# Values' bias copied to its bank by ScalarE, a bank each for the second layer's queries, keys and values, and all orders of work laid anew

### Which function is being tuned?

```python
def _att_layer(h, mask, wv, bv, wk, bk, wq, bq):
    v = jnp.tanh(h @ wv + bv)
    q = jnp.tanh(h @ wq + bq)
    k = jnp.tanh(h @ wk + bk)
    scores = jnp.einsum('bnd,bmd->bnm', q, k)
    att = jax.nn.softmax(scores * mask - NEG * (1.0 - mask), axis=2)
    return jnp.einsum('bnm,bmd->bnd', att, v)
h1 = jnp.tanh(x @ enc_w + enc_b)
h2 = _att_layer(h1, mask, a1_wv, a1_bv, a1_wk, a1_bk, a1_wq, a1_bq)
h3 = _att_layer(h2, mask, a2_wv, a2_bv, a2_wk, a2_bk, a2_wq, a2_bq)
```

### What does the change do?

ScalarE now writes the values' bias into `qkv_ps` with a copy of the broadcast bias row (`lay_bias`), for layer 1 after the keys' tanh and for layer 2 after layer 1's values; the bias matmul, its rows, its selecting matrix and their preparation on VectorE and GpSimd are gone. In the second layer queries go to `turn_ps[1]` and keys to `score_ps[1]`, values stay in `qkv_ps`. All lists of steps are new, and the oldest age in the repeated round is 3 instead of 4. The diff, with the lists of the other engines, `HEAD` and `TAIL` left out:

```diff
@@ -30,7 +30,7 @@
 SLOTS = 3
 HEAD_ROUNDS = 3
 TAIL_ROUNDS = 5
-LAST_AGE = 4
+LAST_AGE = 3
...
@@ -41,29 +41,29 @@
 
 ORDER = {
     "tensor": """
-        scores0.2-2 turn_a0-0 turn_a1-0 scores1.2-2 queries.1-1 scores2.2-2 turn_a2-0 turn0.2-2
-        turn_a3-0 scores3.2-2 keys.1-1 turn1.2-2 cheb_ht-0 last_prop-3 values.1-1 cheb_weights-0
-        last_fold-3 turn2.2-2 scores0.1-1 cheb_prop3-0 turn3.2-2 scores1.1-1 cheb_fold3-0
-        spread_inv.2-2 attend.2-2 cheb_prop2-0 scores2.1-1 turn0.1-1 cheb_fold2-0 mlp1-2
-        turn1.1-1 scores3.1-1 mlp2-2 cheb_prop1-0 mlp3-2 turn2.1-1 turn3.1-1 cheb_fold1-0
-        spread_inv.1-1 attend.1-1 gcn_prop-2 queries.2-1 gcn_fold-2 enc_ht-0 keys.2-1 encode-0
-        values.2-1""".split(),
+        cheb_fold1-1 spread_inv.1-2 attend.1-2 gcn_prop-3 queries.2-2 keys.2-2 gcn_fold-3
+        enc_ht-1 values.2-2 encode-1 scores0.2-2 scores1.2-2 turn_a0-0 queries.1-1 scores2.2-2
+        turn_a1-0 turn_a2-0 turn0.2-2 keys.1-1 scores3.2-2 turn_a3-0 cheb_ht-0 turn1.2-2
+        last_prop-3 values.1-1 cheb_weights-0 turn2.2-2 last_fold-3 scores0.1-1 cheb_prop3-0
+        turn3.2-2 scores1.1-1 cheb_fold3-0 spread_inv.2-2 attend.2-2 cheb_prop2-0 scores2.1-1
+        turn0.1-1 cheb_fold2-0 mlp1-2 turn1.1-1 scores3.1-1 mlp2-2 cheb_prop1-0 mlp3-2 turn2.1-1
+        turn3.1-1""".split(),
...
@@ -417,6 +432,11 @@
 
         def first(g):
             return g.n == 0
+
+        def qkv_bank(a, k):
+
+
+            return (turn_ps[1] if k == 2 else score_ps[1] if k == 1 else qkv_ps) if a else qkv_ps
 
         def wait_rows(eng, g, i):
...
@@ -539,10 +557,7 @@
             gp.memset(ones_bf[:], 1.0).then_inc(consts_done, 1)
             gp.memset(ones_row[:], 1.0).then_inc(consts_done, 1)
             gp.memset(nhalf[:], -0.5).then_inc(consts_done, 1)
-            gp.memset(pick_bf[:], 0.0).then_inc(consts_done, 1)
-            for a in range(2):
-                gp.memset(bv_rows[a][:], 0.0).then_inc(consts_done, 1)
-            pool.wait_ge(consts_done, 7)
+            pool.wait_ge(consts_done, 4)
             gp.affine_select(out=ident[:], in_=ident[:], compare_op=ALU.not_equal, fill=1.0, base=0,
                              pattern=[[-1, P]], channel_multiplier=1).then_inc(consts_done, 1)
 
@@ -716,12 +731,19 @@
                 sc.activation(h1_t[:], pre_ps[:, 1, :], ACT.Tanh, bias=enc_bs[:])\
                     .then_inc(h1_done, 1)
 
+            def lay_bias(g, a, after):
+
+                act.wait_ge(qkv_done, after)
+                sc.activation(qkv_ps[:].rearrange("p (i h) -> p i h", h=H),
+                              bv_f[a][:].unsqueeze(1).to_broadcast([P, RB, H]), ACT.Copy)\
+                    .then_inc(bias_laid, 1)
+
             def take(g, a, k, whole, high, bias):
 
                 for n, to in enumerate((high[a], whole)):
                     if n and follows(g, a):
                         act.wait_ge(qkv_split, 4 * g.n + 2 * a + k - 1)
-                    sc.activation(to[:], qkv_ps[:], ACT.Tanh, **bias).then_inc(qkv_done, 1)
+                    sc.activation(to[:], qkv_bank(a, 2 - k)[:], ACT.Tanh, **bias).then_inc(qkv_done, 1)
 
             def queries(g, a):
                 if first(g) and a == 0:
@@ -732,10 +754,14 @@
             def keys(g, a):
                 act.wait_ge(qk_ready, 4 * g.n + 2 * a + 2)
                 take(g, a, 1, k_t, k_hi, {"bias": kq_bs[a][1][:]})
+                if a == 0:
+                    lay_bias(g, 0, 10 * g.n + 4)
 
             def values(g, a):
                 act.wait_ge(v_ready, 2 * g.n + a + 1)
                 sc.activation(v_n[a][:], qkv_ps[:], ACT.Tanh).then_inc(qkv_done, 1)
+                if a == 0:
+                    lay_bias(g, 1, 10 * g.n + 5)
 
             def exponent(i):
                 def f(g, a):
...
@@ -1228,24 +1231,22 @@
                     pe.wait_ge(h1_done, g.n + 1)
                 else:
                     pe.wait_ge(attended, 2 * g.n + 1)
-                if follows(g, a):
-
-                    pe.wait_ge(qkv_done, 10 * g.n + 5 * a)
-                te.matmul(qkv_ps[:], att_ws[a][2][:], source(g, a)[:], start=True, stop=True)\
+                if follows(g) and a == 0:
+
+                    pe.wait_ge(qkv_done, 10 * g.n)
+                te.matmul(qkv_bank(a, 2)[:], att_ws[a][2][:], source(g, a)[:], start=True, stop=True)\
                     .then_inc(qk_ready, 1)
 
             def keys(g, a):
-                pe.wait_ge(qkv_done, 10 * g.n + 5 * a + 2)
-                te.matmul(qkv_ps[:], att_ws[a][1][:], source(g, a)[:], start=True, stop=True)\
+                pe.wait_ge(attended if a else qkv_done, 2 * g.n + 1 if a else 10 * g.n + 2)
+                te.matmul(qkv_bank(a, 1)[:], att_ws[a][1][:], source(g, a)[:], start=True, stop=True)\
                     .then_inc(qk_ready, 1)
 
             def values(g, a):
-                if first(g):
-                    pe.wait_ge(bias_rows, 3 + (a + 1) * (3 + 2 + RB - 1))
-                pe.wait_ge(qkv_done, 10 * g.n + 5 * a + 4)
-                te.matmul(qkv_ps[:], pick_bf[:, :],
-                          bv_rows[a][:].rearrange("p i h -> p (i h)"), start=True, stop=False,
-                          skip_group_check=True)
+
+                pe.wait_ge(bias_laid, 2 * g.n + a + 1)
+                if a:
+                    pe.wait_ge(attended, 2 * g.n + 1)
                 for i in range(RB):
                     mm = te.matmul(qkv_ps[:, i * P:(i + 1) * P],
                                    source(g, a)[:, i * P:(i + 1) * P], att_ws[a][0][:],
@@ -1262,6 +1263,9 @@
                 part = slice(i * P, (i + 1) * P)
                 if i == 0:
                     pe.wait_ge(qkv_done, 10 * g.n + 5 * a + 3)
+                if i == 1 and a:
+
+                    pe.wait_ge(qkv_done, 10 * g.n + 9)
                 te.matmul(score_ps[i % 2][:], q_hi[a][:, part], k_hi[a][:], start=True, stop=False)
                 if i == 0:
                     pe.wait_ge(qkv_split, 4 * g.n + 2 * a + 2)
```

More of the change, by code:

```diff
@@ L50 @@
-        values.2-1""".split(),
-    "scalar": """
[L52 to L57, removed]
@@ L58 @@
-    "vector": """
[L59 to L63, removed]
+        cheb_fold1-1 spread_inv.1-2 attend.1-2 gcn_prop-3 queries.2-2 keys.2-2 gcn_fold-3
@@ new lines @@
+    "scalar": """
+        exp2.1-2 mlp1-3 copy_pt1.1-2 mlp2-3 row_sum0-0 exp3.1-2 cheb_copy1-1 copy_pt2.1-2
+        copy_pt3.1-2 copy_inv.1-2 row_sum1-0 gcn_copy-3 queries.2-2 keys.2-2 enc_ht-1 row_sum2-0
+        row_sum3-0 values.2-2 encode-1 copy_at0-0 exp0.2-2 queries.1-1 copy_at1-0 copy_at2-0
+        exp1.2-2 keys.1-1 copy_pt0.2-2 copy_at3-0 cheb_ht-0 exp2.2-2 copy_pt1.2-2 last_copy-3
+        exp3.2-2 copy_pt2.2-2 cheb_copy3-0 copy_pt3.2-2 exp0.1-1 copy_inv.2-2 cheb_copy2-0
+        exp1.1-1 values.1-1 copy_pt0.1-1""".split(),
@@ L64 @@
+    "vector": """
+        cheb_fold2-1 mask3.1-2 invert.1-2 mlp3-3 stats_gcn-3 cheb_fold1-1 norm_gcn-3 stats_enc-1
+        attend.1-2 norm_enc-1 stats_cheb-0 gcn_fold-3 enc_ht-1 stats_last-3 mask0.2-2
+        norm_cheb-0 split_at0-0 mask1.2-2 split_at1-0 split_at2-0 norm_last-3 mask2.2-2
+        split_at3-0 cheb_ht-0 mask3.2-2 cheb_weights-0 invert.2-2 last_fold-3 mask0.1-1
+        cheb_fold3-0 mask1.1-1 attend.2-2 mask2.1-1""".split(),
     "gpsimd": """
-        norm_last-4 add_mlp_bias-3 roots-1 cheb_u3-1 split_qk.1-2 mask_bias-2 more_roots-1
@@ L66 @@
-        cheb_f0-1 norm_gcn-3 add_cheb_bias-0 norm_enc-1 split_qk.2-2 norm_cheb-0""".split(),
+        norm_enc-1 split_qk.2-2 norm_cheb-0 add_mlp_bias-2 norm_last-3 roots-0 split_qk.1-1
+        add_cheb_bias-0 cheb_u3-0 mask_bias-1 more_roots-0 cheb_f0-0 norm_gcn-2""".split(),
 }
@@ L73 @@
         cheb_fold3-0 cheb_prop2-0 cheb_fold2-0 cheb_prop1-0 cheb_fold1-0 enc_ht-0 encode-0
[L74 to L83, removed]
+        turn_a0-1 queries.1-0 turn_a1-1 turn_a2-1 turn_a3-1 cheb_ht-1 keys.1-0 cheb_weights-1
@@ new lines @@
+        scores0.1-0 cheb_prop3-1 scores1.1-0 cheb_fold3-1 scores2.1-0 turn0.1-0 values.1-0
+        cheb_prop2-1 cheb_fold2-1 scores3.1-0 turn1.1-0 cheb_prop1-1 turn2.1-0 cheb_fold1-1
+        turn3.1-0 spread_inv.1-0 attend.1-0 queries.2-0 keys.2-0 values.2-0 enc_ht-1 encode-1
+        scores0.2-0 scores1.2-0 turn_a0-2 turn_a1-2 queries.1-1 scores2.2-0 scores3.2-0
+        turn_a2-2 turn0.2-0 keys.1-1 turn1.2-0 turn_a3-2 cheb_ht-2 values.1-1 scores0.1-1
+        scores1.1-1 cheb_weights-2 turn2.2-0 turn3.2-0 cheb_prop3-2 spread_inv.2-0 attend.2-0
@@ L84 @@
+        cheb_fold3-2 scores2.1-1 mlp1-0 cheb_prop2-2 turn0.1-1 cheb_fold2-2 scores3.1-1
+        turn1.1-1 mlp2-0 cheb_prop1-2 mlp3-0 turn2.1-1 turn3.1-1""".split(),
     "scalar": """
         row_sum0-0 row_sum1-0 row_sum2-0 row_sum3-0 cheb_ht-0 copy_at0-0 copy_at1-0 copy_at2-0
-        copy_at3-0 cheb_copy3-0 row_sum0-1 row_sum1-1 row_sum2-1 cheb_copy2-0 cheb_copy1-0
-        enc_ht-0 row_sum3-1 encode-0 copy_at0-1 queries.1-0 copy_at1-1 copy_at2-1 keys.1-0
```

(106 more changed lines are left out.)

### What does the profiler show before the change?

One profiled execution on the slowest core, in us unless ns is written; L12 is line 12 of the kernel. 1 busy time (PEld: TensorE's weight loads), 2 busy tenths in 40 slices (PEclk: granted clock), 3 DMA queues, 4 the chain that ended last, 5 costly groups with the idle time before them and its releaser, 6 DMA issues.

```text
span 784.7 us, 11493 instructions
## 1 busy us (share of the span) xinstructions
PE 726.3 (93%) x3675; PEld 514.7 (66%) x3711; DVE 594.1 (76%) x1706; ACT 428.7 (55%) x901; POOL 349.4 (45%) x476
## 2 busy tenths in 40 slices
PE   8788999999999999999999999999999999999886
PEld 4366767667675766757676766767676676766663
DVE  3576769787888878788887978878797877876443
ACT  3264747475555747565564846456474645546440
POOL 6152627272543716264462726346272625524301
PEclk9998999999999999999999999999999999999999
DMA  6100200303012030202102030201203020000000
GB/s 179 57 2 0 61 14 4 92 0 82 14 30 66 8 88 1 82 14 64 32 11 84 1 82 14 81 14 22 75 0 95 1 82 15 20 15 21 1 8 7
DMA packets 37388, 30.17 MB, mean 38 GB/s; under 512 B 24016, under 2 KB 25552, under 8 KB 37328
## 3 DMA queue, kind: packets, MB, share of 16 engines
q1 hardware_dynamic: 36336, 29.20, 13.9%
q10 hardware_dynamic: 992, 0.23, 0.1%
HBM read 27.27 MB, written 2.15 MB: 37 GB/s over the span
## 4 chain that ended last, share of the span: by engine, by line
PE 55%; DVE 31%; issue 6%; POOL 4%; ACT 2%; DMA 1%; POOLq 0%; SPq 0%; ACTq 0%; DVEq 0%
PE pre_ps L1160 10%; PE turn_ps L1317 6%; PE post_ps L1160 5%; PE qkv_ps L1250 4%; PE turn_ps L1283 4%; PE score_ps L1268 3%; DVE score_ps L967 3%; PE score_ps L1269 2%; DVE at_lo L875 2%; PE score_ps L1265 2%; DVE u_pair_post L889 2%; DVE x L1024 2%; DVE u_pair_post L887 2%; PE pre_ps L1148 2%; POOL rstd_pre L552 2%
## 5 line engine op out<-in xcount | busy, mean ns | idle before, releaser
L747 ACT ACTIVATE negz<-negz,negmax 128x512 f32<-128x512 f32 x128 | 92.4, 722 | 104.8 <-DVE negmax L975 104.7
L967 DVE TENSOR_TENSOR score_ps<-score_ps,a_nat 128x512 f32<-128x512 f32 x128 | 88.7, 693 | 35.2 <-PE score_ps L1269 34.7
L1317 PE MATMUL turn_ps<-pt,v_n 128*128 128x512 f32 x224 | 102.9, 602 | 4.2 <-ACT pt L754 4.2
L975 DVE CUSTOM_DVE_ANT_0 negz<-score_ps,gate 128x512 f32<-128x512 f32 x128 | 88.5, 692 | 5.0 <-POOL gate L627 0.6
L1160 PE MATMUL pre_ps<-at_hi,u_pair_pre 128*128 128x512 f32 x192 | 86.9, 453 | 2.0 <-DVE u_pair_pre L889 2.0
L552 POOL TENSOR_TENSOR rstd_post<-vareps_post,nhalf 128x4 f32<-128x4 f32 x32 | 32.7, 1023 | 114.0 <-DVE vareps_post L851 113.9
L754 ACT ACTIVATE pt<-turn_ps 128x512 f32<-128x512 f32 x128 | 74.4, 595 | 12.5 <-PE turn_ps L1283 12.5
L619 POOL TENSOR_TENSOR tmp<-e 128x256 f32<-128x256 f32 x16 | 13.5, 846 | 149.6 <-DVE c L935 149.6
L1160 PE MATMUL pre_ps<-at_lo,u_pair_pre 128*128 128x512 f32 x192 | 75.8, 395 | 0.0
L1283 PEld LDWEIGHTS turn_ps<-ident,negz 128*128 128x128 f32 x512 | 61.2, 142 | 21.6 <-issue 16.2
L1283 PE MATMUL turn_ps<-ident,negz 128*128 128x128 f32 x512 | 74.4, 273 | 0.5 <-DVE h_t L993 0.5
(11 more groups left out here) (168 smaller groups left out, 1767.8 us busy)
## 6 DMA issues: line engine op xcount, KB each, us to landing
a_nat<-in_adj SPq DMA_DIRECT2D x15, 1024.0 KB, 5.7
inv_row<-inv_d SPq DMA_DIRECT2D x28, 256.0 KB, 3.7
x_in<-in_x SPq DMA_DIRECT2D x16, 128.0 KB, 2.3
out<-x_out SPq DMA_DIRECT2D x16, 128.0 KB, 2.5
a_nat<-in_adj SPq DMA_DIRECT2D x4, 256.0 KB, 4.6
inv_d<-inv_total SPq DMA_DIRECT2D x28, 2.0 KB, 2.2
cheb_ws<-in_L_gnn_weight ACTq DMA_DIRECT2D x2, 64.0 KB, 3.6
att_w<-in_L_gnn_a_wv SPq DMA_DIRECT2D x2, 64.0 KB, 3.8
```

Of the source, the lines that this page charges most:

```text
L747: sc.activation(probs[:, i, :], negz[:, i, :], ACT.Exp, bias=negmax[:, i:i + 1], scale=-1.0, accum_out=total[:, i:i + 1]).then_inc(probs_d ...
L967: ve.tensor_tensor(score_ps[i % 2][:], score_ps[i % 2][:], a_nat[s][:, i, :], ALU.mult)\
L975: ve.tensor_tensor_reduce(negz[:, i, :], score_ps[i % 2][:], gate[:, i, :], -1.0, 3.0e38, ALU.add, ALU.min, negmax[:, i:i + 1]).then_inc(b ...
L1317: mm = te.matmul(turn_ps[0][:], v_n[a][:, j * P:(j + 1) * P], pt[:, j, :], start=(j == 0), stop=(j == RB - 1))
```

### How fast was the old version?

| what | value |
|---|---|
| time, median of 3 runs | 786.78 us (786.37 to 787.41) |
| profiled execution, its own time | 786.54 us |
| span of the profiled execution | 784.7 us |
| granted clock of TensorE, mean over the span | 0.995 |
| TensorE matmul busy | 726.3 us, 3675 instructions |
| VectorE busy | 594.1 us, 1706 instructions |
| ScalarE busy | 428.7 us, 901 instructions |
| GpSimd busy | 349.4 us, 476 instructions |

### Faster or slower?

New time over old: 0.9687, so faster.

The changed kernel takes 761.32 us (median of 4, 759.73 to 764.33) against 786.63 us (median of 4): ratio 0.9687, 95% interval 0.9664 to 0.9709. It is 25.3 us faster; 11.0 us were forecast, with a range whose low end was 767 us.

A forecast was written before the change was run, and what follows sets the result against it. The prediction took TensorE, busy 93% of the span, to bound the kernel: 786.8 less 7.4 us for bias matmuls and 3.6 us for waits gives 775.8 us, range 767 to 784, with ScalarE's copies hidden.

The forecast's parts named there:

- TensorE sets the time: Whole kernel: TensorE is busy 93% of the span, against 55% for ScalarE and 76% for VectorE.
- Nothing hides that: TensorE's stream: each of 32 bias matmuls costs about 0.23 us, unhidden, so removing them saves 7.4 us.
- Most of the wait for h_t stays: TensorE before encoding: values fill part of the wait; 0.4 to 0.5 us a graph, half counted, 3 to 4 us.
- The other orders count nothing: Head and tail: their changed orders were counted as nothing, plus or minus 3 us.
- The copies cost ScalarE 19 us, hidden: ScalarE: 32 added copies at 0.586 us, 19 us, hide in other work between keys and values; 45% idle.
- The forecast's way to the slower side: Copies delay exponents and probability copies TensorE awaits, 0.6 us twice a graph, 19 us, ending at 798 us; slower 0.07.

### Why was the prediction wrong?

The main cause of the 25.3 us is the new lists of steps, which the separate banks make possible. With all lists put back to the old ones, bias copy and banks kept, the kernel took 779.64 us against 761.32: the lists bring 18.3 us and copy and banks together 7.0 us. Of the 18.3 us, one block of the repeated round carries 10.8: keys right behind the second layer's queries, and the values ahead of the encoder. With that block alone in its old order the kernel took 772.15 us. With one bank again under the new lists it took 799.21 us. The bias copy is not needed for the gain: with the bias matmul back, new lists and banks kept, the kernel took 762.43 us.

The forecast was 7.4 us for the bias matmuls, 3.6 us for the waits and nothing for the rest, 11.0 us in all. Measured by taking back first the block, then all other lists, then copy and banks, the block is worth 10.8 us, the other lists 7.5 us, and copy and banks 7.0 us. The shares depend on that order: the same block put alone into the old lists brought 3.3 us.

- **TensorE sets the time.** Right: busy 93% before, 94% after, and each change of the round was a change in its waits or its stream.
- **"Nothing hides that": each bias matmul costs TensorE 0.23 us, 7.4 us in all.** The size of the matmul was right, and with old lists and separate banks copying the bias instead gave 7.0 us. That these are the matmuls' and not the banks' is read from the starts (0.23 us less at each of the two places, 0.46 us a round); the banks with the bias matmul and the old lists were not run. The Trainium skill, "TensorE: Matmul & The Clock Gate", section Back-to-back issue gap, gives about 0.216 us for an isolated matmul of 512 columns and about 0.131 us for a sustained stream; the starts here, in a stream, give 0.23 us and do not bear the second figure out. But it is no gain of its own. Moved to ScalarE with nothing else changed, the kernel took 786.93 us, since in one shared bank the copy waits for the keys' tanh and the values wait for the copy. And with the matmul put back under the new lists it took 762.43 us, as good as the changed kernel, since it hides in two waits of TensorE for h_t's low part, which VectorE makes (the split of h_t). The step failed, "nothing hides that": the same term is worth 7 us or nothing, depending on whether a wait stands right behind it.
- **Most of the wait for h_t stays, and half of 0.4 to 0.5 us a graph is to be counted, 3 to 4 us.** TensorE waits in each round for the low part of h_t, the encoder's input. The mechanism (values placed ahead of the encoder fill that wait) was right and the size was wrong. The forecast had the stretch from the second layer's queries to the end of values and encoder 0.7 us shorter, since ScalarE first computes four tanh results and the encoder would come later. It did not: the encoder started 4.78 to 4.80 us after the queries with the old block and with the new one, and the stretch became 1.04 us shorter (6.40 to 5.36 us). So the values' 0.8 us went into the wait in full, and the block brought 0.90 us a round, over twelve repeated rounds 10.8 us. Halving it because the other orders are new too had no ground in a row; a gain partly taken back is what happened (0.58 us a round, a new wait of 0.36 us) when the block alone stood in the old lists, but the lists as a whole avoid it.
- **The other orders count nothing.** This was as large a miss: with all new lists except the block the kernel took 772.15 us, with all old ones 779.64, 7.5 us more. TensorE also waited twice a round for the pair of high and low parts that VectorE makes for the graph convolution and the last propagation, `u_pair_post` (0.28 and 0.18 us), 8.0 us over 30 waits before, and that was left out of the sum. With the new lists except the block these waits are gone from the round, which is 0.51 us shorter than with the old lists; over twelve rounds that is 6.1 of the 7.5 us. Which entries of the lists do it was not tried.
- **The copies cost ScalarE 19 us, hidden.** They took 32 times 0.60 us and were nearly hidden: the round is 0.16 us longer with them than with the bias matmuls. The forecast's way to the slower side, copies that delay what TensorE awaits, is what the copy alone showed (786.93 us), at a size that cancelled the gain and did not exceed it.

Why does the encoder start at a fixed distance from the queries? GpSimd and VectorE before, from their timelines (`q_lo` and `k_lo` are the low parts of queries and keys, which GpSimd subtracts; `x` is the graph convolution's sum on VectorE):

```profile
433.16 1.27 POOL L633 TENSOR_TENSOR q_lo<-q_t,q_hi 128x512 fp32r<-128x512 f32 x1 [2.04 <-ACT q_t L724]
```

```profile
433.39 1.31 DVE L1024 SCALAR_TENSOR_TENSOR x<-s,x 128x256 f32<-128x256 f32 x1
434.74 0.69 DVE L883 TENSOR_TENSOR h_t<-pre_ps,h_t 64x512 fp32r<-64x512 f32 x1
```

and after:

```profile
417.22 1.27 POOL L648 TENSOR_TENSOR q_lo<-q_t,q_hi 128x512 fp32r<-128x512 f32 x1 [2.06 <-ACT q_t L746]
```

```profile
418.03 0.74 DVE L1027 SCALAR_TENSOR_TENSOR x<-s,x 128x256 f32<-128x256 f32 x1
418.82 0.69 DVE L886 TENSOR_TENSOR h_t<-pre_ps,h_t 64x512 fp32r<-64x512 f32 x1
```

Both times VectorE's addition to x ends 0.27 to 0.28 us after GpSimd's q_lo (434.70 after 434.43, 418.77 after 418.49), however early it started, and the split of h_t comes next. GpSimd's q_lo starts once ScalarE has written q_t, 2.46 us after the queries' matmul before and 2.45 us after. So queries, q_t, q_lo, x, split, encoder is a chain that the old and the new block share. After the change ScalarE's copy of h_t (418.17 to 418.78) ends at the same time and would hold the split as well. This chain is read from the traces. No run took q_lo away, but with one bank under the new lists it had ended (437.30) before x began:

```profile
438.47 0.43 DVE L1024 SCALAR_TENSOR_TENSOR x<-s,x 128x256 f32<-128x256 f32 x1
438.51 1.51 POOL L648 TENSOR_TENSOR k_lo<-k_t,k_hi 128x512 fp32r<-128x512 f32 x1 [1.21 <-ACT k_t L746]
```

There x took 0.43 us, and the split waited for ScalarE's copy of h_t instead.

### What carries over to other kernels?

When the busiest engine waits at a few fixed places in a round, the gain of a shorter instruction is decided by what stands between it and the next wait. Ahead of a wait that another chain of work holds at its time, the 32 bias matmuls were worth nothing (762.43 against 761.32 us); with no such wait behind them, their removal and the banks brought 7.0 us. So look first at which chain holds the wait and move work in front of it; one reordered block, 10.8 us, was worth more here than the removal of 32 matmuls. A separate bank by itself brought the encoder no sooner in the old order; it let the bias copy be made early, and it is what permits the better order: without it the new order took 37.9 us more.
